# Softmax of the gates on 32 partitions, and gate rows copied to all partitions through device memory

## The edit

The softmax now lies on 32 partitions, in 16 blocks of 32 samples. ScalarE copies the logits out of PSUM with the bias added (`logit_t`); VectorE turns each 32x32 block, adds the high and low parts, does the softmax, and turns the gates back, so that row j of `logit_t` is gate j. SyncE writes the six rows to device memory, waits for that, and reads them back with 128-fold replication into `gate_b`, two rows (or one) a transfer. This happens in SyncE's queue between the first eight and the last eight weight loads of a step. The turning and copying matmuls on TensorE and their copies on ScalarE are gone. `shifted` is put before VectorE's split for the third unit, `gate_rows` behind it. The scratch of GpSimd's gathers is set to 8192.

```diff
+            def gates_round(Q, parts, Pb):
+                sp.wait_ge(rows_rdy, Q + 1)
+                sp.dma_start(gates_dram[bass.ds(Q, 1), :].rearrange("a (j n) -> (a j) n", j=GROWS),
+                             logit_t[0:GROWS, :]).then_inc(gates_out, 16)
+                sp.wait_ge(gates_out, Q * 16 + 16)
+                if not isinstance(Pb, int) or Pb:
+                    sp.wait_ge(pair_done, Pb)
+                for lo, hi in parts:
+                    sp.dma_start(gate_b[:, lo:hi, :].rearrange("p j n -> p (j n)"),
+                                 gates_dram[bass.ds(Q, 1), lo * N:hi * N].broadcast_to([P, (hi - lo) * N]))\
+                        .then_inc(gates_in[lo // 2], 16)
...
+            FOR_SHARED, FOR_L0, FOR_L1 = ((4, 6),), ((0, 2), (2, 4), (4, 6)), ((1, 2), (2, 4), (4, 5))
...
                 stream(src, first, STEP // 2, U, off, start)
-                gate_load(g, q)
+                if g is not None:
+                    gate_load(g, Q + 1)
+                gates_round(Q, parts, Pb)
                 stream(src, first + STEP // 2, STEP // 2, U + STEP // 2, off)
...
-                    for bt in range(NBT):
-                        mm = nc.tensor.matmul(gps[1][:, bt * n:(bt + 1) * n],
-                                              logit_t[:, bt * P:(bt + 1) * P], adder, start=True, stop=True)
...
-                for bt in range(NBT):
-                    mm = nc.tensor.matmul(gps[0][0:LOGIT_ROWS, bt * P:(bt + 1) * P], g12[:, bt, :], ident_r[:, :],
-                                          start=True, stop=True)
...
-                        nc.tensor.matmul(gps[1 - n % 2][:, :], pick[:, j:j + 1].broadcast_to([12, P]),
-                                         gate_t, start=True, stop=True).then_inc(bc_done, 1)
...
-                    nc.scalar.activation(logit_t[0:rows_, :], gps[0][0:rows_, :], ACT.Copy).then_inc(logit_evac, 1)
+                    nc.scalar.activation(logit_t[0:rows_, :], gps[0][0:rows_, :], ACT.Identity,
+                                         bias=gbias[0:rows_, bass.ds(col, 1)]).then_inc(logit_evac, 1)
...
-                    nc.scalar.activation(gate_t, gps[0][0:12, :], ACT.Copy).then_inc(gt_evac, 1)
...
-                    nc.scalar.activation(gate_b[:, order[n], :], gps[1 - n % 2][:, :], ACT.Copy).then_inc(gb_rdy, 1)
...
+            def shifted(Q, n, shared_at=None):
+                t = slice(0, n)
+                dve.wait_ge(logit_evac, Q + 1)
+                after(link(nc.vector.transpose(flat, logit_t[:, :])))
+                after(link(nc.vector.tensor_tensor(lg[:, :, t], turned[:, :, t], turned[:, :, n:2 * n], ALU.add)))
+                after(link(nc.vector.tensor_reduce(mx[:, :], lg[:, :, t], AX.X, ALU.max)))
+                nc.vector.tensor_tensor(lg[:, :, t], lg[:, :, t], mx[:, :, None].broadcast_to([GCOL, blocks, n]),
                                         ALU.subtract).then_inc(shift_rdy, 1)
+                if shared_at is not None:
+                    link(nc.vector.tensor_copy(turned[:, :, 0:GROWS:GROWS - 1], gsh[:, :, bass.ds(shared_at, 2)]))
+            def gate_rows(Q, n, shared_at=None):
+                t = slice(0, n)
                 dve.wait_ge(exp_rdy, Q + 1)
                 after(link(nc.vector.tensor_reduce(mx[:, :], lg[:, :, t], AX.X, ALU.add)))
                 after(link(nc.vector.reciprocal(rs[:, :], mx[:, :])))
+                inv = rs[:, :, None].broadcast_to([GCOL, blocks, n])
...
+                    after(link(nc.vector.tensor_tensor(turned[:, :, 1:1 + n], lg[:, :, t], inv, ALU.mult)))
+                nc.vector.transpose(logit_t[:, :], flat).then_inc(rows_rdy, 1)
...
                 for j in range(1, STEP - 1):
+                    if j == 1 and gates:
+                        shifted(*gates)
                     split_lo(U + j + 1, (j + 1) % 2, (off + j + 1) % RAW, V + (off + j + 1) // RAW)
                     if j == 1 and gates:
-                        softmax(*gates)
+                        gate_rows(*gates)
...
-    nc = bacc.Bacc("TRN2", target_bir_lowering=False, num_devices=1)
+    nc = bacc.Bacc("TRN2", target_bir_lowering=False, num_devices=1, dynamic_dma_scratch_size=8192)
```

More of the change, by code:

```diff
@@ L43 @@
 LOGIT_ROWS = 66
-ONES_ROW = 32
 U_SH0, U_T0, U_SH1, U_DENSE = 0, STEP, STEP * (T + 1), STEP * (T + 2)
@@ L54 @@
 PAIRS = 8 * (T + 1) + 8 * T
-BCASTS = 2 + 6 * T + 4 * T
-GATE_LOADS = 16 + 32 * 2 * T
+GROWS, GCOL = 6, 32
 DENSE_COLS = TOP1 // 2 + N
@@ L94, in build @@
         gw = sb("gw", [P, KT, LOGIT_ROWS], f32r)
[L95 to L106, removed]
+        logit_t = sb("logit_t", [GCOL, N])
+        turned = sb("turned", [GCOL, N // GCOL, GCOL])
+        gbias = sb("gbias", [GCOL, GATED])
+        blocks = N // GCOL
+        lg = sb("lg", [GCOL, blocks, NE])
+        gsh = sb("gsh", [GCOL, blocks, NE])
+        mx, rs = (sb(name, [GCOL, blocks]) for name in ("mx", "rs"))
+        warm = sb("warm", [P, 2])
         ident = prod[:, 0, 0:P]
-        ident_r = sb("ident_r", [P, P], f32r)
         idx = sb("idx", [P, IDX], i32)
@@ L113, in build @@
         bias_t1, bias_t2, w3 = tower_c[:, 0:MT1], tower_c[:, MT1:MT1 + MT2], tower_c[:, MT1 + MT2:]
+        gates_dram = nc.dram_tensor("gates_dram", (HALVES * GATED, GROWS * N), f32, kind="Internal").ap()
         main = [bank(f"main{i}") for i in range(2)]
@@ L145, in build @@
         logit_evac = sem("logit_evac")
-        lt_done = sem("lt_done")
         shift_rdy = sem("shift_rdy")
         exp_rdy = sem("exp_rdy")
[L149 to L153, removed]
+        rows_rdy = sem("rows_rdy")
+        gates_out = sem("gates_out")
+        gates_in = [sem(f"gates_in{i}") for i in range(GROWS // 2)]
         chain = sem("chain")
@@ L193, in steps, with gate_set @@
             return h * HALF_STEPS, h * (HALF_STEPS + 1)
+        def gate_set(j, Q, h):
+            return gates_in[j // 2], (Q + 1 if j >= 4 else Q - h) * 16
         @block.sync
@@ L224, in top2, with gated_stream @@
                     unit(w_top2, d, (U + d) % RAW, U + d, cols=2 * TOP2)
-            def gated_stream(src, first, U, off, g, q, start=0):
+            FOR_SHARED, FOR_L0, FOR_L1 = ((4, 6),), ((0, 2), (2, 4), (4, 6)), ((1, 2), (2, 4), (4, 5))
+            def gated_stream(src, first, U, off, Q, parts, Pb, g=None, start=0):
                 stream(src, first, STEP // 2, U, off, start)
-                gate_load(g, q)
+                if g is not None:
+                    gate_load(g, Q + 1)
+                gates_round(Q, parts, Pb)
                 stream(src, first + STEP // 2, STEP // 2, U + STEP // 2, off)
@@ L235, in _ @@
             for h in range(HALVES):
-                (first, base), gated = places(h), h * GATED
+                (first, base), gated, p0 = places(h), h * GATED, h * PAIRS
                 if h == 0:
@@ L241, in _ @@
                         unit(w0, c, c, c)
-                gated_stream(w0, 0, first, first % RAW, 0, gated + 1, start=1 if h == 0 else 0)
+                gated_stream(w0, 0, first, first % RAW, gated, FOR_SHARED, p0, g=0, start=1 if h == 0 else 0)
                 if h:
@@ L245, in _ @@
                 with sp.Fori(0, T) as t:
-                    gated_stream(w0, STEP + t * STEP, base + U_T0 + t * STEP, 0, t + 1, gated + 2 + t)
+                    gated_stream(w0, STEP + t * STEP, base + U_T0 + t * STEP, 0, gated + 1 + t, FOR_L0, p0 + 8 + t * 8,
+                                 g=t + 1)
                 stream(w1, 0, STEP, base + U_SH1, 0)
@@ L253, in _ @@
                 off = U_T1 % RAW
-                gated_stream(w1, STEP, base + U_T1, off, T + 1, gated + T + 2)
+                p1 = p0 + 8 * (T + 1)
+                gated_stream(w1, STEP, base + U_T1, off, gated + T + 1, FOR_L1, p1, g=T + 1)
                 with sp.Fori(0, T - 2) as t:
-                    gated_stream(w1, 2 * STEP + t * STEP, base + U_T1N + t * (STEP + MT1), off, T + 2 + t,
-                                 gated + T + 3 + t)
+                    gated_stream(w1, 2 * STEP + t * STEP, base + U_T1N + t * (STEP + MT1), off, gated + T + 2 + t,
+                                 FOR_L1, p1 + 8 + t * 8, g=T + 2 + t)
                     stream(w_top, t * MT1, MT1, base + U_T1N + STEP + t * (STEP + MT1), off)
@@ L263, in _ @@
                     sp.dma_start(gw_raw[:, :], gs_w).then_inc(gw_in, 16)
+                gates_round(gated + 2 * T, FOR_L1, p1 + 8 * (T - 1))
                 stream(w1, STEP * T + STEP // 2, STEP // 2, late + STEP // 2, off)
@@ L382, in gated_step, with plain_step @@
[L382 to L398, removed]
+            def plain_step(U, E, S, between=None):
+                expert(0, U, E, S=S, between=between)
+                expert(1, U + 1, E + 1)
+                with pe.Fori(0, 6) as i:
@@ L399, in gated_step @@
                     for c in range(2):
-                        expert(c, U + 4 + c + i * 2, E + 4 + c + i * 2)
+                        expert(c, U + 2 + c + i * 2, E + 2 + c + i * 2)
                 expert(0, U + 14, E + 14)
```

(126 more changed lines are left out.)

72 lines of the change are left out of this document (13 added, 59 removed).

## The program it belongs to

```python
e = stack([tbl_0[ids[:, 0]], ..., tbl_4[ids[:, 4]]], axis=1)          # (1024, 5, 1024)
def _ple_layer(x, W, b, Gw, Gb, Gsw=None, Gsb=None):                  # T=4 tasks, 2 own + 2 shared experts
    xe = x[:, EXPERT_IN_IDX, :]
    eo = relu(einsum('bed,edh->beh', xe, W) + b)                      # ten 1024x1024 experts
    gates = softmax(einsum('btd,tdk->btk', x[:, :T, :], Gw) + Gb, axis=-1)
    task_out = einsum('btk,btkh->bth', gates, eo[:, SEL, :])
    if Gsw is None:
        return task_out
    gs = softmax(x[:, T, :] @ Gsw + Gsb, axis=-1)                     # ten gates
    return concatenate([task_out, einsum('be,beh->bh', gs, eo)[:, None, :]], axis=1)
z = layer 1 of layer 0 of e
h = concatenate([z, dense_ctx], axis=1)
y = relu(relu(h @ W_top1 + b_top1) @ W_top2 + b_top2) @ W_top3        # 4112 -> 512 -> 256 -> 1
```

## Where the time went without the edit

| | before |
|---|---|
| median of 3 runs | 2163.16 us |
| span of the profiled execution, and its own time | 2130.1 us of its first to last instruction; timed runs 2161.07 to 2168.05 us |
| TensorE matmul busy | 2096.8 us (98%), granted clock 0.996 |
| VectorE busy | 1361.7 us (64%) |
| ScalarE busy | 774.0 us (36%) |
| GpSimd busy | 151.4 us (7%) |
| chain that ended last | PE 89%, POOL 6%, issue 2%, DVE 2%, ACT 1%, DMA 1% |
| moved by DMA | 208.08 MB, mean 98 GB/s |
| VectorE transpose of 128x256 | mean 412 ns (x144) |
| stretch 1000 to 1060 us / 1060 to 1200 us | PE busy 60.00 us / 130.29 us |

### One profiled run, no edit

One profiled execution on the slowest core, in us unless ns is written; L12 is line 12 of the kernel. 1 busy time (PEld: TensorE's weight loads), 2 busy tenths in 40 slices (PEclk: granted clock), 3 DMA queues, 4 the chain that ended last, 5 costly groups with the idle time before them and its releaser, 6 DMA issues.

```text
span 2130.1 us, 27384 instructions
## 1 busy us (share of the span) xinstructions
PE 2096.8 (98%) x9148; PEld 1678.2 (79%) x9148; DVE 1361.7 (64%) x1521; ACT 774.0 (36%) x1068; POOL 151.4 (7%) x152
## 2 busy tenths in 40 slices
PE   7999999999999999999998999999999999999999
PEld 6878787778878787878786787877887787878787
DVE  4668787886256665646656687877853466556564
ACT  3243333333333333332433333334333333433333
POOL 5700000000000000000455000000000000000000
PEclk9999999999999999999999999999999999999999
DMA  6623223222233222223454222232332222323231
GB/s 193 189 88 98 80 89 89 89 89 89 81 91 97 87 94 87 89 89 99 137 162 148 81 95 80 88 90 87 90 98 81 89 89 89 99 79 97 82 97 40
DMA packets 62801, 208.08 MB, mean 98 GB/s; under 512 B 11668, under 2 KB 11988, under 8 KB 62742
## 3 DMA queue, kind: packets, MB, share of 16 engines
q1 hardware_dynamic: 54432, 186.30, 28.6%
q0 software_dynamic: 7488, 20.98, 3.1%
q10 hardware_dynamic: 822, 0.09, 0.0%
HBM read 207.34 MB, written 0.00 MB: 97 GB/s over the span
## 4 chain that ended last, share of the span: by engine, by line
PE 89%; POOL 6%; issue 2%; DVE 2%; ACT 1%; DMA 1%; POOLq 0%; ACTq 0%; DVEq 0%
PE main L296 26%; PE main L298 25%; PE main L297 25%; POOL eo_b L287 6%; PE top L296 3%; PE top L298 3%; PE top L297 3%; PE gps L331 2%; PE gps L333 2%; PE gps L378 1%; PE gps L351 1%; DVE act_lo L804 1%; DVE slots L939 0%; DMA eo_sh<-in_tbl,idx 0%; DVE w_lo L797 0%
## 5 line engine op out<-in xcount | busy, mean ns | idle before, releaser
L296 PE MATMUL main<-act_hi,w_hi 128*128 128x512 f32 x2568 | 1012.9, 394 | 13.9 <-DVE act_lo L804 8.4
L298 PE MATMUL main<-act_hi,w_lo 128*128 128x512 f32 x2568 | 1002.1, 390 | 0.0
L297 PE MATMUL main<-act_lo,w_hi 128*128 128x512 f32 x2568 | 1001.6, 390 | 0.0
L797 DVE TENSOR_TENSOR w_lo<-raw,w_hi 128x1024 fp32r<-128x1024 f32 (+1 forms) x360 | 439.5, 1221 | 675.2 <-ACT w_hi L498 674.6
L498 ACT ACTIVATE w_hi<-raw 128x1024 fp32r<-128x1024 f32 (+1 forms) x360 | 380.4, 1057 | 1064.7 <-PE main L298 959.5
L296 PEld LDWEIGHTS main<-act_hi,w_hi 128*128 128x128 f32 x2568 | 482.8, 188 | 143.0 <-issue 30.9
L298 PEld LDWEIGHTS main<-act_hi,w_lo 128*128 128x128 f32 x2568 | 482.9, 188 | 101.9
L297 PEld LDWEIGHTS main<-act_lo,w_hi 128*128 128x128 f32 x2568 | 483.2, 188 | 97.5
L872 DVE TENSOR_TENSOR slots<-slots,prod 128x1024 f32<-128x1024 f32 (+1 forms) x200 | 244.7, 1223 | 5.9
L287 POOL DMA_INDIRECT eo_b<-in_tbl,idx x144 | 147.3, 1023 | 1001.2 <-DVE slots L872 915.9
L866 DVE TENSOR_TENSOR prod<-eo_sh,gate_b 128x1024 f32<-128x1024 f32 x136 | 165.6, 1218 | 1.0
(11 more groups left out here) (80 smaller groups left out, 722.3 us busy)
## 6 DMA issues: line engine op xcount, KB each, us to landing
raw<-in_w SPq DMA_DIRECT2D x320, 512.0 KB, 3.6
raw<-in_w_top SPq DMA_DIRECT2D x32, 512.0 KB, 3.6
eo_b<-in_tbl,idx POOLq DMA_INDIRECT x144, 2.9
raw<-in_w_top SPq DMA_DIRECT2D x4, 256.0 KB, 2.6
gw_raw<-in_g_w SPq DMA_DIRECT2D x16, 16.0 KB
comb<-in_g_b SPq DMA_DIRECT2D x16, 0.0 KB
raw<-in_dense_t SPq DMA_DIRECT2D x4, 32.0 KB, 1.8
bias<-in_b ACTq DMA_DIRECT2D x2, 40.0 KB
```

The source lines that it names most:

```text
L296: nc.tensor.matmul(dst, lhs_hi, rhs_hi, start=start, stop=False)
L297: nc.tensor.matmul(dst, lhs_hi, rhs_lo, start=False, stop=False)
L298: return nc.tensor.matmul(dst, lhs_lo, rhs_hi, start=False, stop=stop)
L797: nc.vector.tensor_tensor(w_lo[0:parts, slot, 0:cols], raw[0:parts, rawslot, 0:cols], w_hi[0:parts, slot, 0:cols], ALU.subtract).then_inc( ...
```

## Expected

The prediction took TensorE to bound the kernel where the change acts (busy 98% of the span). Removed matmuls give 73 us, less 8 for late weights and 5 at gathers: 60 us, so 2104 us, range 2088 to 2128.

## Measured

The edit saved 2.9% of the run time.

The changed kernel took 2102.17 us (median of 4 runs, 2094.69 to 2104.75) against 2165.61 us before (median of 4): a ratio of 0.9706, 95% interval 0.9682 to 0.9731. It is faster by 3%, some 61 to 63 us. The profiled execution itself took 2094.69 us, the fastest of the four, with a span of 2092.6 us.

What follows compares the result with a forecast made beforehand.

Steps and rivals of the forecast that it cites:

- The price of a matmul: TensorE's stream between expert matmuls: 84 row copies cost about 0.6 us each, 18 rounds of logit turns 1.2 us; 73 us with gate turns.
- VectorE late for the third unit: Six layer 0 steps: turn and small operations ahead of VectorE's split make TensorE wait about 1.3 us each, 8 us in all.
- The gate rows come 1 to 2 us late: At the fourth unit: first rows land 1 to 2 us after VectorE wants them; its idle 0.5 us per later unit absorbs this.
- The first step of each half: Steps ending on GpSimd's gathers, 6% of the chain: they give about 5 us of the gain back.
- The total: Whole kernel: 73 - 8 - 5 = 60 us gained, giving 2104 us.
- The strongest way to the other side: All 16 task steps: round trip 5 us longer, VectorE blocks weight splits, TensorE loses 5 us more each; 2185 us; slower 0.06.

## Review

### Why the prediction was right, and where a part of it missed

The forecast was 2104 us in a range of 2088 to 2128; 2102.17 us were measured. The main cause is the one it named: TensorE bounds this kernel, and every row copy and turn that is taken out of its stream of matmuls gives its whole distance back. With all of them put back on idle data, where nobody waits for them, the changed kernel took 2162.6 us, as much as before (ratio 1.0006, 0.9989 to 1.0023). So the 61 us are TensorE's time. All else that the change brought and took (the old chain of waits, 50 copying transfers of 22 MB, 22 us more of VectorE, 56 us less of ScalarE) was still changed in that run, and together it moved the total by nothing that can be measured; whether two of these parts cancel each other was not tested.

- **The price of a matmul, read from the distance of its neighbours (0.6 us for a row copy, 1.2 us for a round of logit turns).** This carried the sum, and it held. The forecast had 50 us for 84 row copies, less 3 us where two stand together; with these copies alone put back the kernel took 43.1 us more, and in the traces a step got longer by 0.58 us for each of six copies and by 0.54 us for each of four. The turns, less the waits that they hide, make up the other 17.3 us of the 60.4. The group's busy time would have misled: 36.7 us for 84 copies is less than they cost. In the timeline a copy starts 0.33 us behind the matmul ahead of it, the next one 0.42 us behind the copy and the one after 0.34 us later, where 0.23 us is the usual distance.
- **VectorE late for the third unit, 1.3 us in six steps, 8 us.** This held in place, size and cause. The waits in the trace of the changed kernel are 1.67, 1.48, 1.33, 1.38, 1.38 and 1.22 us, 8.5 us in all, for the reason given: 4 us of products of the last step, then 1.6 us of softmax ahead of the split.
- **The gate rows come 1 to 2 us late and cost nothing, since VectorE catches up.** The delay was mis-sized: VectorE stood 2.5 to 4.0 us at its first product in a layer 0 step. That it costs nothing was true for the changed kernel, where TensorE had no second wait. But the reserve was small. With the softmax moved behind the split TensorE came up to 1.5 us sooner to the units behind, the rows no sooner, VectorE stood 4.2 to 4.4 us for them in four of the six steps, and TensorE waited 0.7 to 1.3 us for a later unit instead; that kernel's ratio was the same 0.9706. So the two terms were not separate costs, as the sum had them: one chain of VectorE's work, round trip and first product sets both. With the round trip started 2.5 us earlier as well, VectorE stood 1.0 us, a layer 0 step fell from 92.5 to 91.0 us in the trace, and TensorE's waits at the third and the sixth unit were gone; by time (2096.5 us, ratio 0.9689, 0.9663 to 0.9714) the difference to the changed kernel stays within the intervals.
- **The first step of each half, beside which the embeddings are gathered, gives 5 us back, because the chain ends on GpSimd there.** This is the step that failed. It was drawn from one profile, in which these two steps took 97.7 and 110.5 us and GpSimd's gathers held 6% of the chain that ended last. A second one, of the kernel before with another size of gather scratch (which does nothing to the time, ratio 0.9989), had 113.6 and 127.2 us there, and its chain had GpSimd for 1%. In the first of the two steps the gathers held 58% of the chain in the one profile and 7% in the other, so the premise was that of an unusual execution. What the change does to these steps stays open. The changed kernel had 106.2 and 121.8 us, and the four profiles without the removed matmuls had 228 to 239 us for both steps together, against 208 and 241 us before: 5 us can't be found in that. What ends the waits there is not settled either: one of ScalarE's in the changed kernel, 10.9 us ahead of a rounding of weights, has a releaser that the profile can't name.
- **The total, within 2 us.** In the steps without gathers the forecast was 68 - 8 = 60 us, and they got 57.1 us shorter (1921.7 to 1864.6 us), or 58.8 us in a second profile of the changed kernel with another gather scratch (1862.9 us). The step behind the first gathers alone took 93.6 us in the one profile, where it began at a granted clock of 0.55, and 90.8 us in the other, where it began at 1.00. So the steps that the sum was worked out for came out as it had them. The whole kernel gained 60.9 us by the medians (2163.1 to 2102.2), 58 to 69 us by the interval; the rest, 2 to 4 us by the medians, would be the two steps with gathers, where the forecast had none (the 5 us that it took off are what the removed matmuls cost there), but that is less than the times can tell. That their term did the total no harm is luck in part, as its reason did not hold.

The strongest way to the other side, a round trip 5 us longer that stops VectorE ahead of the weights, did not come: in the changed kernel the write landed after 2.7 to 3.6 us, and the first rows 3.2 to 4.4 us after their issue. A small form of it came in the kernel with the softmax moved, where VectorE stood 1.3 to 1.9 us longer for the rows in four steps of layer 0 and TensorE met a new wait.

### What to carry to other kernels

Price a small matmul inside a dense stream by how far it pushes the next big one away, not by its busy time; here 84 of them with 36.7 us busy cost some 43 us of kernel time. The path that took their place, 22 MB more of transfers beside DMA engines busy for about a third of the span and 22 us more of VectorE, cost nothing that can be measured beyond some 8 us of waits for late weights, which the matmuls, put back, hid again. When the work goes to a transfer instead, find the last moment at which its consumer can still catch up, and place the issue in its queue by that: one weight load's place started the write some 2.5 us sooner in each step, and the write then landed in 1.6 us instead of 2.7 us. Look at more than one profiled execution before a term is built on a stretch that waits for gathers.

### What was not expected of the hardware

Some waits of TensorE are paid twice. The stretches of the changed kernel around its wait of 4.2 us at 58.9 us (PE, PEld, DVE, ACT and POOL busy, then the granted clock, DMA share, GB/s), and behind them those around its wait of 4.7 us at 123.6 us:

```profile
55.00:60.00 5.00, 1.14 (x3) 0.98 (x4) 2.51 (x6) 3.25 (x4) 0.36 (x1) 0.78 0.20 51
60.00:65.00 5.00, 5.00 (x14) 3.90 (x13) 3.62 (x7) 0.00 (x0) 3.77 (x4) 0.54 0.63 191
65.00:70.00 5.00, 5.00 (x23) 4.14 (x23) 1.54 (x3) 1.64 (x2) 4.08 (x4) 1.00 0.51 170
...
120.00:125.00 5.00, 1.41 (x3) 1.06 (x4) 5.00 (x8) 5.00 (x10) 0.00 (x0) 0.77 0.14 41
125.00:130.00 5.00, 5.00 (x14) 3.46 (x13) 4.92 (x7) 1.78 (x3) 0.00 (x0) 0.55 0.19 66
```

After either wait the granted clock is 0.54 or 0.55 over 5 us, most of it on the lower of the two levels (1.2 GHz), and TensorE starts 14 matmuls where 23 fit at full clock: about 2 us more on top of the wait. The waits of 1.2 to 1.7 us in layer 0 left the clock at 1.00. The length of a wait alone does not tell: behind one of 1.8 us at 102.1 us the clock was 1.00, behind one of 1.0 us at 586.8 us, among 16-row matmuls of the tower, it was 0.50.

In the trace 512 columns take 0.43 us from start to start at the lower level and 0.227 us at the upper. The page "TensorE: Matmul & The Clock Gate" of the Trainium skill, section "Wait — 56ns, not 53.3ns?", gives N ÷ 1.2 GHz for a cold array, which is 0.427 us and agrees, and N ÷ 2.4 GHz plus some 2.5 ns for a warm one, which is 0.216 us; the 0.227 us measured here are 5% more.
